# A decoder layer with routed experts: internal planes of 1,792 token rows and a last stage in 14 columns

## What was changed

- `x2_rows` and `expert_rows` have 1,792 rows for each of their two planes, in the order of the tokens, without empty lines. The rows and the gates are stored in four transfers each, of 56 partitions, where two of 128 were. The stores of zeros to the empty lines of `expert_rows` are gone.
- Each gate is doubled (the reciprocal is taken of half the sum), and the last operation of an expert tile becomes result times doubled gate plus the fetched old row. A token's two results then add up to twice (old row + output), and the epsilon of the last norm is 4e-5 in place of 1e-5, so that the factor of two drops out. The last stage reads no old rows, and needs one addition in place of two.
- The fetched rows stay until that operation, in 8 buffers in place of 4 (`RING`); the results keep 4 (`OUT_RING`). TensorE's and VectorE's expert loops start after 8 tiles and have 8 tiles in a turn, in place of 4 and 4.
- The last stage lays the 1,792 tokens out as 128 partitions with 14 rows each. It loads both planes in three parts (4, 5 and 5 columns), norms in four groups (4, 4, 4 and 2 columns), adds on VectorE alone, leaves all rows of the norm but one to ScalarE, and stores each group in one transfer.

The diff, with lines left out:

```diff
...
-    RING = 4
-    yd = nc.dram_tensor("expert_rows", (2 * NT, D), F32, kind="Internal").ap()
-    x2d = nc.dram_tensor("x2_rows", (2 * NT, D + E), F32, kind="Internal").ap()
+    RING = 8
+    OUT_RING = 4
+    TOKENS = B * T
+    PARTS = [(0, 4), (4, 9), (9, FULL)]
+    GROUPS = [(0, 4), (4, 8), (8, 12), (12, FULL)]
+    yd = nc.dram_tensor("expert_rows", (2 * TOKENS, D), F32, kind="Internal").ap()
+    x2d = nc.dram_tensor("x2_rows", (2 * TOKENS, D + E), F32, kind="Internal").ap()
...
         eps6 = sb("eps6", [P, 1])
+        eps5x4 = sb("eps5x4", [P, 1])
         zero = sb("zero", [P, P])
...
         yb = sb("yb", [P, 2, P])
-        ys = sb("ys", [P, RING, P])
+        ys = sb("ys", [P, OUT_RING, P])
...
         d_rows_stored = sem("d_rows_stored")
-        d_zeroed = sem("d_zeroed")
         d_gates_stored = sem("d_gates_stored")
...
         gathered = [sem(f"gathered{i}") for i in range(RING)]
-        scattered = [sem(f"scattered{i}") for i in range(RING)]
-        sums_loaded = [[sem(f"sums_loaded{i}_{q}") for q in range(PAIRS // QT)] for i in range(2)]
-        o_first_sum = sem("o_first_sum")
+        scattered = [sem(f"scattered{i}") for i in range(OUT_RING)]
+        sums_loaded = [sem(f"sums_loaded{n}") for n in range(len(PARTS))]
         chain = sem("chain")
...
-            return 1 if q < PAIRS // QT - 2 else 2
+            return 1 if q == len(GROUPS) - 1 else 0
...
         ATTENTION_CONSTS = 7
-        POOL_CONSTS = 17
+        POOL_CONSTS = 19
         WARM = 5
...
                 sp.dma_start(w1s[:, e, :], a["L0_ffn_W1"][e]).then_inc(w1_loaded, 16)
-            for b in range(2):
-                pads = slice(b * HALF + T, (b + 1) * HALF)
-                sp.dma_start(yd.rearrange("(p n) d -> p n d", p=P)[pads],
-                             zero[pads].unsqueeze(1).broadcast_to([HALF - T, 2 * PAIRS, D])).then_inc(d_zeroed, 16)
             with sp.Fori(CR, PAIRS - CR + 1, CR) as p0:
...
             sp.wait_ge(d_rows_normed, PAIRS // QT)
-            rows2 = x2d.rearrange("(p c t) d -> p c t d", p=P, c=2)
-            for c in range(2):
-                sp.dma_start(rows2[:, c, :, 0:D], x2[:, :, :]).then_inc(d_rows_stored, 16)
+            rows2 = x2d.rearrange("(c t b i) d -> b c i t d", c=2, t=PAIRS, b=2)
+            for b in range(2):
+                for c in range(2):
+                    sp.dma_start(rows2[b, c, :, :, 0:D], x2[b * HALF:b * HALF + T, :, :]).then_inc(d_rows_stored, 16)
             sp.wait_ge(r_gates, 1)
-            for c in range(2):
-                sp.dma_start(rows2[:, c, :, D:], gates[:, 0]).then_inc(d_gates_stored, 16)
-
-            sp.wait_ge(d_zeroed, 32)
-            for r in range(RING):
-                sp.wait_ge(scattered[r], 16 * ((KT - r + RING - 1) // RING))
-            for q in range(PAIRS // QT):
-                part = slice(q * QT, (q + 1) * QT)
+            for b in range(2):
+                for c in range(2):
+                    sp.dma_start(rows2[b, c, :, :, D:], gates[b * HALF:b * HALF + T, 0]).then_inc(d_gates_stored, 16)
+
+            for r in range(OUT_RING):
+                sp.wait_ge(scattered[r], 16 * ((KT - r + OUT_RING - 1) // OUT_RING))
+            for n, (first, end) in enumerate(PARTS):
                 for i in range(2):
-                    sp.dma_start(wide[:, i, part],
-                                 yd.rearrange("(p c t) d -> p c t d", p=P, c=2)[:, i, part]).then_inc(sums_loaded[i][q], 16)
-            for q in range(PAIRS // QT):
-                part = slice(q * QT, (q + 1) * QT)
+                    sp.dma_start(wide[:, i, first:end],
+                                 yd.rearrange("(c p n) d -> p c n d", c=2, p=P)[:, i, first:end]).then_inc(sums_loaded[n], 16)
+            out_rows = out.rearrange("b i d -> (b i) d").rearrange("(p n) d -> p n d", p=P)
+            for q, (first, end) in enumerate(GROUPS):
                 sp.wait_ge(o_rows_act, q + 1)
-                sp.wait_ge(o_rows_dve, q + 1)
-                for b in range(2):
-                    sp.dma_start(out.rearrange("(t b) i d -> b i t d", b=2)[b][:, part],
-                                 wide[b * HALF:b * HALF + T, 0, part]).then_inc(o_stored, 16)
-            sp.wait_ge(o_stored, 32 * (PAIRS // QT))
+                if rows_here(q):
+                    sp.wait_ge(o_rows_dve, sum(1 for n in range(q + 1) if rows_here(n)))
+                sp.dma_start(out_rows[:, first:end], wide[:, 0, first:end]).then_inc(o_stored, 16)
+            sp.wait_ge(o_stored, 16 * len(GROUPS))
...
             pool.memset(eps5[:, :], 1e-5).then_inc(pool_consts, 1)
+            pool.memset(eps5x4[:, :], 4e-5).then_inc(pool_consts, 1)
             pool.memset(one[:, :], 1.0).then_inc(pool_consts, 1)
...
                       allow_small_or_imprecise_dtypes=True).then_inc(pool_consts, 1)
-            pool.iota(line1[:, :], [[0, 1]], base=1, channel_multiplier=1,
-                      allow_small_or_imprecise_dtypes=True).then_inc(pool_consts, 1)
-            pool.wait_ge(pool_consts, 16)
+            for b in range(2):
+                pool.wait_ge(pool_consts, 16 + b)
+                pool.iota(line1[b * HALF:(b + 1) * HALF, :], [[0, 1]], base=1 + b * T, channel_multiplier=1,
+                          allow_small_or_imprecise_dtypes=True).then_inc(pool_consts, 1)
+            pool.wait_ge(pool_consts, 18)
...
-            top_row = pool.to_reg(2 * NT - 1)
+            top_row = pool.to_reg(2 * TOKENS - 1)
             LAG = 6
...
                     pool.wait_ge(f_rows_turned, k - RING + 1)
-                    pool.wait_ge(f_gates_kept, k - RING + 1)
+                    pool.wait_ge(f_scaled, k - RING + 1)
                 pool.indirect_dma_start(xg[:, r], None, x2d, bass.IndirectOffsetOnAxis(ap=gidx[:, k:k + 1], axis=0),
...
             def scatter(k):
-                r = k % RING
+                r = k % OUT_RING
                 pool.wait_ge(f_scaled, k + 1)
...
             pool.wait_ge(r_index, 1)
-            pool.wait_ge(d_rows_stored, 32)
-            pool.wait_ge(d_gates_stored, 32)
+            pool.wait_ge(d_rows_stored, 64)
+            pool.wait_ge(d_gates_stored, 64)
             for k in range(KT + LAG):
...
                     scatter(k - LAG)
-
-            for q in range(PAIRS // QT):
-                part = slice(q * QT, (q + 1) * QT)
-                pool.wait_ge(sums_loaded[0][q], 16)
-                pool.tensor_tensor(x2[:, part], x2[:, part], wide[:, 0, part], ALU.add).then_inc(o_first_sum, 1)
...
-            def deviations(n, first, end):
+            def deviations(n, first, end, eps=eps5):
                 act.wait_ge(ln_moments, n)
-                act.activation(rstd[:, first:end], mv[:, first:end, 1], ACT.Sqrt, bias=eps5[:, :]).then_inc(ln_deviation, 1)
+                act.activation(rstd[:, first:end], mv[:, first:end, 1], ACT.Sqrt, bias=eps[:, :]).then_inc(ln_deviation, 1)
...
             def last_rows(q):
-
+                first, end = GROUPS[q]
                 act.wait_ge(ln_shift, q + 5)
-                for t in range(q * QT + rows_here(q), (q + 1) * QT):
+                for t in range(first + rows_here(q), end):
                     last = act.activation(wide[:, 0, t], x2[:, t], ACT.Identity, bias=shift[:, t:t + 1], scale=rstd[:, t:t + 1])
...
-            deviations(6, 0, QT)
-            for q in range(1, PAIRS // QT):
-                deviations(q + 6, q * QT, (q + 1) * QT)
+            deviations(6, *GROUPS[0], eps5x4)
+            for q in range(1, len(GROUPS)):
+                deviations(q + 6, *GROUPS[q], eps5x4)
                 last_rows(q - 1)
-            last_rows(PAIRS // QT - 1)
+            last_rows(len(GROUPS) - 1)
...
                 u = r % 2
-                pe.wait_ge(gathered[r], 4 * (k - r) + 16)
+                pe.wait_ge(gathered[r], 2 * (k - r) + 16)
                 if not before(k, 2):
...
             turn_rows(0, 0)
-            tiles(pe, KT - 1, RING, expert_tile)
+            tiles(pe, KT - 1, RING, expert_tile, head=RING)
             expert_tile(KT - 1, (KT - 1) % RING, last=True)
...
             dve.wait_ge(r_exp, 1)
-            link(dve.tensor_scalar(pw[:, 3], pw[:, 1], 1.0, None, ALU.add))
+            link(dve.tensor_scalar(pw[:, 3], pw[:, 1], 1.0, 0.5, ALU.add, ALU.mult))
             dve.reciprocal(pw[:, 2], pw[:, 3]).then_inc(r_first_weight, 1)
...
-            link(dve.tensor_scalar(slot_token[:, :], table[:, 0], -1.0, float(2 * PAIRS), ALU.add, ALU.mult))
-            link(dve.tensor_tensor(slot_token[:, :], slot_token[:, :], table[:, 1], ALU.add))
+            link(dve.tensor_scalar(slot_token[:, :], table[:, 1], float(2 * T), -1.0, ALU.mult, ALU.add))
+            link(dve.tensor_tensor(slot_token[:, :], slot_token[:, :], table[:, 0], ALU.add))
             dve.tensor_scalar(gidx[:, :], slot_token[:, :], 0.0, None, ALU.max).then_inc(r_index, 1)
...
                 dve.wait_ge(f_biased, k + 1)
-                if not before(k, RING):
```

(43 more changed lines are left out.)

## The program it belongs to

```python
x = layernorm(x + favorplus_attention(x, Wq, Wk, Wv, Wo, bo, proj))
x = layernorm(x + cross_attention(x, ctx, w_sim, b_sim, W_qv, b_qv))
# experts: E = 8, F = 512, the two largest of 8 routing probabilities, rescaled to a sum of 1
def ffn(x):
    h = gelu(layernorm(x @ Wr1 + br1) * ln_scale + ln_bias)
    p = softmax(h @ Wr2 + br2)
    mask = one_hot of the top 2 of p, times p, divided by their sum
    output = 0
    for e in range(E):
        x1, x2 = split(x @ W1[e] + b1[e])
        output += ((x1 * gelu(x2)) @ W2[e] + b2[e]) * mask[:, :, e]
    return output
return layernorm(x + ffn(x))       # eps 1e-5
```

## Baseline

| | us |
|---|---|
| median of 3 runs | 451.37 (450.81 to 451.44) |
| the profiled execution's own time | 452.93 |
| span of the profiled execution | 450.9 |
| busy PE (TensorE) | 382.2 |
| busy DVE (VectorE) | 311.9 |
| busy ACT (ScalarE) | 228.9 |
| busy POOL (GpSimd) | 138.2 |

### Its profile

How to read it: one execution, slowest core, us unless ns; L and a number is a source line. 1 busy time by engine, 2 the same in 40 slices (tenths; PEclk the granted TensorE clock), 3 DMA queues, 4 the chain that set the end, 5 groups by cost and what they waited for, 6 DMA issues and landing times.

```text
span 450.9 us, 10353 instructions
## 1 busy us (share of the span) xinstructions
PE 382.2 (85%) x3237; PEld 301.2 (67%) x3238; DVE 311.9 (69%) x967; ACT 228.9 (51%) x590; POOL 138.2 (31%) x189
## 2 busy tenths in 40 slices
PE   7699999987999999999999898441399999999700
PEld 4366656664777888778886665340399999999700
DVE  2699999976777666776566336779467777777626
ACT  2355565555544555544554315453166666666504
POOL 4341112200000100001100120306746777776441
PEclk9899999999999999999999999755599999999955
DMA  6999910000365556665550150411111111112063
GB/s 135 212 256 220 381 50 1 1 1 1 85 178 152 139 148 186 167 185 140 138 138 1 42 146 0 133 55 12 25 33 40 43 48 45 48 40 49 17 185 83
DMA packets 33972, 44.64 MB, mean 99 GB/s; under 512 B 12650, under 2 KB 26733, under 8 KB 33932
## 3 DMA queue, kind: packets, MB, share of 16 engines
q1 hardware_dynamic: 31404, 39.72, 33.8%
q0 software_dynamic: 2240, 4.28, 3.8%
q10 hardware_dynamic: 288, 0.13, 0.1%
HBM read 38.74 MB, written 5.70 MB: 99 GB/s over the span
## 4 chain that ended last, share of the span: by engine, by line
PE 77%; DVE 8%; DMA 4%; ACT 3%; POOL 3%; issue 2%; SPq 2%; DVEq 0%; ACTq 0%; POOLq 0%
PE PS L1236 14%; PE PS L1052 9%; PE PS L1033 9%; PE PS L1005 9%; PE PS L1246 7%; PE PS L980 6%; PE PS L1017 4%; PE PS L936 4%; PE PS L1122 2%; PE PS L971 2%; PE PS L947 2%; PE PS L929 2%; POOL turned L614 2%; DMA wide<-in_x 2%; DMA wide<-expert_rows 1%
## 5 line engine op out<-in xcount | busy, mean ns | idle before, releaser
L1236 PE MATMUL PS<-xgT,arena 128*128 128x128 f32 x560 | 70.3, 280 | 0.0
L1236 PEld LDWEIGHTS PS<-xgT,arena 128*128 128x128 f32 x560 | 67.5, 197 | 0.0
L731 ACT ACTIVATE mid<-PS,nm 128x500 f32<-128x500 f32 x48 | 31.9, 673 | 55.2 <-DVE nm L1391 55.2
L1378 DVE COPY turned<-PS 128x500 f32<-128x500 f32 x48 | 32.5, 677 | 37.2 <-PE PS L1005 37.1
L1005 PE MATMUL PS<-ident,arena 125*128 125x125 f32 x384 | 51.2, 274 | 2.3 <-ACT turned L717 1.6
L1033 PEld LDWEIGHTS PS<-arena,mid 125*64 125x64 f32 x768 | 43.0, 137 | 8.4 <-issue 8.3
L1005 PEld LDWEIGHTS PS<-ident,arena 125*128 125x128 f32 x384 | 41.3, 141 | 7.4 <-issue 2.7
L875 ACT ACTIVATE turned<-PS,b1c 128x128 f32<-128x128 f32 x140 | 39.9, 368 | 11.6 <-PE PS L1236 10.1
L1033 PE MATMUL PS<-arena,mid 125*64 125x128 f32 x768 | 44.7, 273 | 0.0
L568 POOL TENSOR_TENSOR rm_all<-rs,nm 128x1 f32<-128x1 f32 x16 | 3.7, 234 | 133.7 <-DVE nm L1391 133.7
L1672 DVE SCALAR_TENSOR_TENSOR turned<-PS,b1c,turned 128x128 f32<-128x128 f32 x140 | 39.4, 344 | 7.3 <-PE PS L1236 3.9
(11 more groups left out here) (218 smaller groups left out, 667.8 us busy)
## 6 DMA issues: line engine op xcount, KB each, us to landing
arena<-in_ctx SPq DMA_DIRECT2D x32, 672.0 KB
w1s<-in_L_ffn_W SPq DMA_DIRECT2D x8, 512.0 KB, 7.0
arena<-in_ctx SPq DMA_DIRECT2D x32, 78.0 KB
arena<-in_L_ffn_W SPq DMA_DIRECT2D x8, 256.0 KB, 4.9
x_rows<-xnT SPq DMA_DIRECT2D x2, 1024.0 KB, 7.0
wide<-expert_rows SPq DMA_DIRECT2D x8, 256.0 KB, 5.9
wide<-in_x SPq DMA_DIRECT2D x2, 448.0 KB
out<-wide SPq DMA_DIRECT2D x8, 112.0 KB
```

The costliest lines, as they stand in the source:

```text
L1236: last = pe.matmul(PS[:, 1 + 2 * u + half, c * P:(c + 1) * P], w1t[:, u, half * F + c * P:half * F + (c + 1) * P], xgT[:, u], start=True, ...
```

## On the chip

New time over old: 0.9916, so faster.

| | before | after |
|---|---|---|
| median, first comparison | 451.39 us | 447.85 us |
| ratio | | 0.9916, 95% interval 0.9889 to 0.9943 |
| span of the profiled execution | 450.9 us | 446.3 us |

The same two kernels were compared twice more, on other chips: 450.59 to 448.07 us (ratio 0.9946, 0.9919 to 0.9973) and 450.91 to 447.83 us (0.9921, 0.9893 to 0.9949). The change saves 2.5 to 3.5 us.

The account below looks back on a forecast made before the run. TensorE was taken to pace the expert tiles, and a chain from loads to stores the end. Savings of 3.2 us (last stage) and 1.0 (loops), less 0.1, took 451.37 to 447.3 us, range 445.0 to 449.4.

Parts of the forecast that it names:

- the two places: The expert tiles, where about 1.0 us may come back, and the last stage, forecast to end 3.2 us earlier.
- The chain of the last stage: Loads, additions, moments, norm and stores after the experts: last moments at 443, ScalarE's end near 445.3, span end 447.7.
- The sum: Whole kernel: 3.2 us from the last stage plus 1.0 from the loops, less 0.1 for VectorE's larger operation.
- The saving of 3.2 us: Last stage: the span was to end at 447.7 in place of 450.9, 3.2 us less.
- a half group at the end: Last stage on VectorE: two full groups at 2.4 us each and a half one put the last moments at 443.
- The term for the loops: Expert loops: 6 turns become 2, each turn's end costing TensorE about 0.25 us, so about 1.0 us comes back.
- The operation of VectorE that became larger: Last operation of an expert tile: 0.05 to 0.1 us more, hidden in VectorE's waits; 0.1 us for the last tile.
- The way to a slower kernel: Expert tiles: VectorE sets the pace, 0.2 us more in each of 35 tiles, 7 us, making 454.3 us; slower 0.04.
- the row stores with 56 partitions: Stores of rows ahead of the experts: many microseconds before the first fetch, so they should not count.

## Looking back

### Why the prediction was right, and where it was not

**The direction, the size and the two places were right.** 447.3 us were predicted, with 445.0 to 449.4; 447.85 was measured, and 448.07 and 447.83 in the two repeats. The saving was put at 4.1 us; it measured 3.5, 2.5 and 3.1.

**The main cause is the shorter last stage, and behind it the turns of the expert loops.** The largest part of the first is that GpSimd's addition is gone: 1.0 to 1.4 us, worked out below. From the last W2 multiplications to the end it took 24.92 and 24.09 us in two traces before, and 21.62, 21.47 and 21.52 us in three after: about 3.0 us less. From the third expert tile to the last it took 90.67 us before and 89.25 us after, 1.4 us less.

**The chain of the last stage was read right, though its closeness is partly luck.** Forecast was that VectorE would start the second group about 6.5 us after the first load's issue (437.0 against 430.52), ScalarE would end 14.8 us after it and the span 2.4 us later. The trace has 6.40, 14.64 and 2.39 us. Inside it two errors cancel: a full group on VectorE took 2.19 us and not 2.4, so the last moments ended 12.0 us after the first issue and not 12.5, and ScalarE needed 2.65 us from there and not 2.3. All loads were to have landed 6.5 us after the first issue; the last of six took 8.0, but VectorE's third addition began only at 8.6. (The bytes were put at 1.79 MB; 2 x 1,792 rows of 512 bytes are 1.84 MB. The sum does not use it.) The saving of 3.2 us measured 3.30 in the first pair of traces, 3.0 in the means of two traces before and three after, and 2.6 against the mean of all four traces with the old last stage (24.17 us). It was taken from a trace in which the loads landed late.

**What that saving is made of: GpSimd's addition first, then stores and rows; the short last group gave little.** The prediction let VectorE's second group begin near 437.0 without GpSimd's addition (it was 438.32), counted on a half group at the end, and took 0.55 us for the stores. With the old rows added in the expert tiles and VectorE adding alone, but with 16 columns and two stores per group, the stretch from the last W2 multiplications to the end took 23.63 us, only 0.54 under the mean of four traces with GpSimd's addition. That number misleads, for the fourth load, which VectorE's second addition needs, landed 7.0 us after the first issue in this trace, and 6.5 us after it in the mean of the four others. Counted from that landing to the end of ScalarE's last row, the chain took 10.3, 10.2, 9.9 and 9.9 us with GpSimd's addition, 8.9 us without it, and 8.3 us in each of three traces of the changed kernel. So the addition cost 1.0 to 1.4 us, though GpSimd could start when one of the two planes was there. Put back into the changed kernel, where it waits for both planes (and adds rows of another layout, so its sums are not the reference's), it made these 8.3 us 9.9, and the end 1.98 us longer. Where it cost its time before is seen in two rows of the first trace before (VectorE waits for GpSimd, then a product of 128x4 elements takes 0.94 us):

```profile
438.32 0.69 DVE L1718 TENSOR_TENSOR xnT<-xnT,wide 128x512 f32<-128x512 f32 x1 [1.36 <-POOL xnT L648]
...
440.43 0.94 DVE L1728 SCALAR_TENSOR_TENSOR shift<-mv,rstd 128x4 f32<-128x4 f32 x1
```

The 0.6 us from 8.9 to 8.3 are the layout and the division of the rows. The third and the last group follow at 2.19 us in place of 2.44 each, as VectorE norms no row of the groups before them; from the last group's addition to ScalarE's end it is 3.88 us in place of 3.97. The short last group thus brought 0.1 us here. Its moments were ready early, but ScalarE, with nearly all rows, was busy without a gap from 440.16 to 443.91:

```profile
440.16 1.65 ACT L896 ACTIVATE wide<-xnT,shift,rstd 128x128 f32<-128x128 f32 x4
...
441.90 2.01 ACT L896 ACTIVATE wide<-xnT,shift,rstd 128x128 f32<-128x128 f32 x5
```

From ScalarE's last end to the end of the span it took 3.0 to 3.2 us with two stores and 2.4 with one. Fewer bytes show no clear gain: the fourth load landed after 6.2 to 7.2 us with 16 columns and after 6.2 to 6.6 with 14. In the first pair of traces it came 0.8 us earlier after the change than before it, and that quarter of the 3.30 us is the landing.

**The term for the loops was too small.** The prediction took four turns fewer at 0.25 us each, 1.0 us. Changing only the turns, with 4 buffers and the old last stage, gave 89.31 us from the third tile to the last, against 90.67: 1.36 us. The changed kernel has 89.25. The cost of a slip was right: 0.22 to 0.31 us each, 1.5 together. What was off is what stays: not two such slips but one of 0.1 us. The 8 buffers have no part in it.

**The operation of VectorE that became larger costs nothing that counts.** It went from 0.29 to 0.35 us, inside the 0.05 to 0.1 more that was forecast. The way to a slower kernel, VectorE setting the pace with 0.2 us more in each tile, did not come: TensorE's tiles kept their 2.79 us.

**Missing from the sum was anything ahead of the experts.** The changed kernel's first W1 multiplications began at 325.31, 326.75 and 325.75 us in three traces, against 324.62 and 324.04 in two of the kernel before, 1.6 us later on average. Most of that is there at the first row maximum of the cross attention (GpSimd's operation on it): 109.21, 110.66 and 109.52 us against 109.10 and 107.92. From there to the first W1 multiplications it took 216.1 to 216.2 us after and 215.5 and 216.1 before, so the row stores with 56 partitions, which were to cost nothing, cost little if anything. In the traces where the row maximum was late (108.9 us or more), TensorE's granted clock was 0.92 to 0.96 between 20 and 40 us, part of the time at 1.2 GHz and not at 2.4; it had waited 2.2 to 3.0 us for GpSimd's part of the first key features just before. In those where it was early (107.7 to 108.1), TensorE had waited 1.6 to 2.1 us and the clock was 1.00. All six traces with the change's longer GpSimd setup (one memset and one iota more) were late, and so was one of five without it. Yet moving that setup back gave 448.49 us where the changed kernel took 447.83 on the same chip, and adding it to the kernel before gave a ratio of 1.0021 with an interval from 0.9992 to 1.0049. Whether the change pays for its setup, or the start falls now one way and now the other, is not settled. Either way the later start is the step that the sum lacks between the 4.0 to 4.4 us gained in the two stretches and the 2.5 to 3.5 us in the total.

### What to carry to other kernels

A loop on the engine that sets the pace can cost a slip at each end of a turn, here about 0.25 us: look at the steps between equal instructions, not at the busy share, and write more tiles into a turn. In a last stage that nothing overlaps, count the chain from the landing of the load that decides, not from its issue: so counted, an addition on GpSimd ahead of VectorE's cost 1.0 to 1.4 us here, the second store of each group 0.6 to 0.8, and a short last group gave only 0.1 since ScalarE had become the slower engine. Take more than one trace of the kernel before, since one landing of the loads can pass for a quarter of the gain.

### What the runs showed that was not expected

**GpSimd's additions held up a tiny operation of VectorE.** The product that gives the shift of the norm (128x4 elements) takes 0.16 us, but 0.94 us at 440.43 in the first trace before, ending at 441.37 as GpSimd's run of additions ended at 437.03 + 4.33 = 441.36. In the second trace it ran from 438.30 to 439.24, and GpSimd ended at 439.22; with only the turns changed it took 1.00 us. In the changed kernel, where GpSimd adds nothing, all four take 0.16. The Trainium skill, page "SBUF — State Buffer", section "Who interferes with whom", says that a VectorE instruction with two SBUF inputs contends with a GpSimd instruction that reads SBUF, and that the ports they share are an exclusive lock. By that rule the 0.78 us are a lock and no slow arithmetic; the ends that match to 0.02 us agree with it. They are a part of what GpSimd's addition cost.

**An issue of a store over fewer partitions was not cheaper.** 338 ns for 128 partitions, 404 ns for 56, 574 ns for 64 (medians of SyncE's issues). The 56 and the 64 also differ in their layout in HBM, so the number of partitions alone is not shown to be the cause. Splitting each store of the changed kernel in two halves of 64 added 1.52 us behind ScalarE's last row.

**The same loads land at different times.** With the code of the last stage unchanged, GpSimd's second addition could start 6.51, 5.64, 5.08 and 5.00 us after the first load was issued (two traces of the kernel before, one with the turns changed, one with the setup added).
